# Cross attention and a mixture of experts in one program: TensorE's code for an expert in other bodies, the second product by row halves, and a wait for each weight matrix apart

**Trace summary.** One profiled execution on the slowest core, in us unless ns is written; L12 is line 12 of the kernel. 1 busy time (PEld: TensorE's weight loads), 2 busy tenths in 40 slices (PEclk: granted clock), 3 DMA queues, 4 the chain that ended last, 5 costly groups with the idle time before them and its releaser, 6 DMA issues.

```text
span 1106.7 us, 26236 instructions
## 1 busy us (share of the span) xinstructions
PE 963.5 (87%) x7515; PEld 700.6 (63%) x7515; DVE 710.1 (64%) x1840; ACT 567.8 (51%) x1276; POOL 373.2 (34%) x537
## 2 busy tenths in 40 slices
PE   5578889898898988978899879989989999898995
PEld 4223334344443435857777768878878889787885
DVE  4766777787777745646576656656647667566653
ACT  3125555555555575323443555756646666456652
POOL 5300112244453363137100233534333443344242
PEclk9869999999999998989899989999999999899998
DMA  4534414162552132136644543545224543434232
GB/s 145 138 74 103 95 51 123 52 188 65 128 126 89 60 127 68 59 125 230 220 146 140 157 124 49 135 121 141 39 44 120 145 118 57 120 56 127 39 49 41
DMA packets 107916, 117.16 MB, mean 106 GB/s; under 512 B 20397, under 2 KB 99961, under 8 KB 107649
## 3 DMA queue, kind: packets, MB, share of 16 engines
q1 hardware_dynamic: 87168, 67.97, 22.4%
q0 software_dynamic: 20064, 47.20, 17.5%
q10 hardware_dynamic: 560, 0.53, 0.1%
HBM read 73.91 MB, written 38.87 MB: 102 GB/s over the span
## 4 chain that ended last, share of the span: by engine, by line
PE 41%; issue 5%; DVE 4%; DMA 3%; ACT 1%; SPq 1%; DVEq 1%; ACTq 0%; POOL 0%; POOLq 0%
PE ff_psH L2215 27%; PE ff_psY L2226 13%; PE ff_psX L2200 1%; DVE ff_actf L2423 1%; DMA ff_xrow<-xn 1%; DVE ff_actl L2416 1%; DMA expert_in<-ff_zeros 1%; DMA out_dram<-ff_x 1%; DVE xl L2406 0%; ACT ff_gel L2281 0%; ACT xh L2267 0%; DVE ff_ysb L2488 0%; ACT ff_acth L2276 0%; DMA ff_x<-out_dram 0%; SPq L1958 0%
## 5 line engine op out<-in xcount | busy, mean ns | idle before, releaser
L2215 PE MATMUL ff_psH<-xh,ff_wx 128*128 128x256 f16 (+1 forms) x1872 | 295.8, 268 | 33.6 <-issue 18.5
L2215 PE MATMUL ff_psH<-xl,ff_wx 128*128 128x256 f16 (+1 forms) x936 | 243.3, 268 | 0.0
L1122 DVE TENSOR_REDUCE fast_negm<-fast_psS 128x2 f32<-128x512 f32 x256 | 169.6, 686 | 89.7 <-PE fast_psS L513 87.9
L2215 PEld LDWEIGHTS ff_psH<-xh,ff_wx 128*128 128x128 f16 x1872 | 181.0, 101 | 58.7 <-issue 32.1
L2185 POOL DMA_INDIRECT out_dram<-ff_ysc,ff_trow x78 | 125.5, 1610 | 220.3 <-ACT ff_ysc L2321 199.8
L884 ACT ACTIVATE fast_PT<-fast_psT 128x512 f32<-128x512 f32 x256 | 145.8, 598 | 75.8 <-PE fast_psT L545 75.6
L2423 DVE SCALAR_TENSOR_TENSOR ff_actf<-ff_psH,ff_b1T,ff_gel 128x256 f32<-128x256 f32 (+1 forms) x234 | 105.4, 453 | 111.2 <-ACT ff_gel L2281 108.6
L2281 ACT ACTIVATE ff_gel<-ff_psH,ff_b1T 128x256 f32<-128x256 f32 (+1 forms) x234 | 104.8, 451 | 77.6 <-PE ff_psH L2215 65.3
L2226 PE MATMUL ff_psY<-ff_wx,ff_acth 128*128 128x256 f16 x840 | 139.8, 273 | 0.0
L513 PE MATMUL fast_psS<-fast_Kz,fast_Qs 128*128 128x512 f16 x256 | 101.0, 406 | 28.9 <-DVE fast_negm L1122 21.3
L2276 ACT ACTIVATE ff_acth<-ff_actf 128x256 f16<-128x256 f32 (+1 forms) x282 | 110.4, 391 | 26.6 <-DVE ff_actf L2423 25.9
(11 more groups left out here) (266 smaller groups left out, 1636.9 us busy)
## 6 DMA issues: line engine op xcount, KB each, us to landing
ff_st<-in_L_ffn_We_dram POOLq DMA_DIRECT2D x12, 1536.0 KB, 7.1
ff_xrow<-expert_in SPq DMA_DIRECT2D x41, 256.0 KB, 2.8
ff_st<-in_L_ffn_We_dram POOLq DMA_DIRECT2D x12, 768.0 KB, 8.5
fast_Qs<-qstk SPq DMA_DIRECT2D x48, 128.0 KB
fast_xbuf<-in_x_dram SPq DMA_DIRECT2D x8, 512.0 KB, 5.0
fast_words<-in_mask_BxSxS_bk_dram SPq DMA_DIRECT2D x8, 512.0 KB, 3.9
fast_xres<-in_x_dram SPq DMA_DIRECT2D x8, 512.0 KB, 4.3
out_dram<-fast_x1s SPq DMA_DIRECT2D x8, 512.0 KB, 5.2
```

The costliest lines, as they stand in the source:

```text
L1122: nc.vector.tensor_reduce(negm[:, two(b), t, 2 * p:2 * p + 2], src, AX.X, ALU.max, negate=True).then_inc(sem["max_done"], 1)
L2215: mm = nc.tensor.matmul(psH[j % stage.banks][:, (half + 1) * NB - rows:(half + 1) * NB], a[:, dt, lo:lo + P], x[:, dt, NB - rows:], start= ...
```

**Timings so far.**

| | before |
|---|---|
| time, median of 3 runs | 1101.34 us (1100.3 to 1101.78) |
| the profiled execution's own time | 1108.87 us |
| its span | 1106.7 us |
| TensorE matmul busy | 963.5 us (87%) |
| TensorE weight load busy | 700.6 us (63%) |
| VectorE busy | 710.1 us (64%) |
| ScalarE busy | 567.8 us (51%) |
| GpSimd busy | 373.2 us (34%) |
| mean granted TensorE clock | 0.954 |
| chain that ended last, TensorE's part in it | 41% |

**Task.**

```python
# x: 8 x 512 x 256; first x = x + cross attention (16 heads), then:
def _L0_ffn_ref(x, Ws1, bs1, Ws2, bs2, We1, be1, We2, be2, Wr, br):
    D, E, HS, HR, TAU = 256, 12, 512, 768, 1.5
    def _geglu(h):
        a, g = jnp.split(h, 2, axis=-1)
        return a * jax.nn.gelu(g, approximate=False)
    xf = x.reshape(-1, Dm)                               # 4096 tokens
    ys = _geglu(xf @ Ws1 + bs1) @ Ws2 + bs2              # the shared expert
    logits = (xf @ Wr + br) / TAU
    top_val, top_idx = jax.lax.top_k(logits, 2)
    top_w = jax.nn.softmax(top_val, axis=-1)
    w = jnp.einsum('nke,nk->ne', jax.nn.one_hot(top_idx, E, dtype=x.dtype), top_w)
    h = jnp.einsum('nd,edh->enh', xf, We1) + be1[:, None, :]
    yE = jnp.einsum('enh,ehd->end', _geglu(h), We2) + be2[:, None, :]
    return (ys + jnp.einsum('end,ne->nd', yE, w)).reshape(B, T, Dm)
# x = x + _L0_ffn_ref(layernorm(x), ...)
```

**Patch.** TensorE's bodies for an expert become four: the half body, the first full block, a nested loop for the blocks over three, and a loop of two passes for the last two. The table on the chip gets a third number for this, the blocks over three. The other engines keep their loops. The second product does the first two pairs for both row halves and then the other four pairs for the first half and for the second, with a semaphore step after each half; VectorE's addition, ScalarE's scaling and GpSimd's rows of the output wait for their half alone. TensorE starts an expert's first product after 8 of the 12 weight pieces (the first matrix) and waits for all 12 before the second product. In a body with weight pieces beside it, the last pair's piece comes after the next block's rows are split. (A declaration of the new tile is left out of the diff.)

```diff
--- before.py
+++ after.py
@@ -1828,11 +1828,11 @@
         self.pairs, self.begun = pairs, name == "shared"
         self.banks = 4 if pairs % 4 == 0 else 3
         self.per = dict(x_loaded=16, xT_mm=1, xh=1, xl=1, h_mm=pairs, gelu=pairs, act=pairs, acth=pairs,
-                        actl=pairs, y_mm=1, y_ready=1)
+                        actl=pairs, y_mm=NBT, y_ready=1)
         if name == "shared":
             self.per.update(x1_loaded=16, saved=16)
         else:
-            self.per.update(meta_loaded=16, w_link=1, w_set=1, t_link=3, t_set=1, y_scaled=1, added=16 * NBT)
+            self.per.update(meta_loaded=16, w_link=1, w_set=1, t_link=3, t_set=1, y_scaled=NBT, y_mm=NBT, y_ready=NBT, added=16 * NBT)
         self.ahead = dict(self.per)
         self.passed = passed or ctx.enter_context(nc.semaphore(f"{name}_passed"))
         self.sem = {n: ctx.enter_context(nc.semaphore(f"{name}_{n}")) for n in self.per}
@@ -1847,7 +1847,7 @@
 
 
 SEEN = 4
-PLACE = 64
+PLACE, OVER = 64, 32
 LISTS = [(0, 0), (0, 1), (1, 0), (1, 1), (1, 2), (1, 3)]
 FIRST_LIST = LAST_PIECES
 AFTER_LISTS = FIRST_LIST + len(LISTS) // 2
@@ -1961,15 +1962,16 @@
         return rowmeta[:, bass.ds((n & 1) * NBT, NBT), :]
 
     def place_of(eng, e):
-        value = nc.values_load(place_i[0:1, bass.ds(e, 1)], engines=[eng.engine], min_val=0, max_val=NBLK * PLACE + PLACE - 1,
+        value = nc.values_load(place_i[0:1, bass.ds(e, 1)], engines=[eng.engine], min_val=0, max_val=(NBLK * PLACE + PLACE) * OVER - 1,
                                skip_runtime_bounds_check_because="built on chip from counts whose sum is two rows a token")
-        return value & (PLACE - 1), value >> PLACE.bit_length() - 1
-
-    def experts(eng, before, body, piece=None, halves=True, unrolled=False):
+        rest = value >> OVER.bit_length() - 1
+        return rest & (PLACE - 1), rest >> PLACE.bit_length() - 1, (value & (OVER - 1)) >> 1
+
+    def experts(eng, before, body, piece=None, halves=True, unrolled=False, first=False):
 
         eng.wait_ge(table_ready, 1)
 
-        def one(e, u, units, at, last):
+        def one(e, u, units, at, over, last):
             if before:
                 before(e, u, last)
             n, rest = (units >> 1, units & 1) if halves else ((units + 1) >> 1, 0)
@@ -1987,6 +1989,17 @@
                 with eng.If(rest > 0):
                     body(e, u, nc.s_assert_within(at, 0, NBLK - 1, skip_runtime_bounds_check_because=
                                                   "an expert with rows has a first block"), None, UN)
+            if first:
+                own(0)
+                with eng.If(over > 0):
+                    with eng.Fori(0, -(-(N // NB - few) // few)) as group:
+                        with eng.If(over > group * few):
+                            with eng.Fori(0, few) as t:
+                                with eng.If(over > group * few + t):
+                                    body(e, u, block_at(1 + group * few + t), None, NB)
+                with eng.Fori(1, few) as t:
+                    own(over + t)
+                return
             lead = 0
             if piece and not last:
                 lead = PIECES // EX_PAIRS
@@ -2180,8 +2193,8 @@
             expert.until(pool, "added", of(expert, "added", n), alone=True)
             nc.gpsimd.tensor_copy(trow[:], target[:]).then_inc(expert.sem["t_link"], 1)
             expert.until(pool, "t_link", of(expert, "t_link", n, 3), alone=True)
-            expert.until(pool, "y_scaled", of(expert, "y_scaled", n, 1), alone=True)
             for j in range(NBT):
+                expert.until(pool, "y_scaled", of(expert, "y_scaled", n, j + 1), alone=True)
                 pool.indirect_dma_start(out=out_rows, out_offset=bass.IndirectOffsetOnAxis(ap=trow[:, j:j + 1], axis=0),
                                         in_=ysc[:, j, :], in_offset=None, bounds_check=N - 1,
                                         compute_op=ALU.add).then_inc(expert.sem["added"], 16)
@@ -2201,7 +2214,7 @@
                                              xrow[stage][:, j, dt * P:(dt + 1) * P], keep["ident"][:])
             mm.then_inc(stage.sem["xT_mm"], 1)
 
-        def ffn(stage, m, wa, wb, more, rows=NB):
+        def ffn(stage, m, wa, wb, more, rows=NB, split=0):
             n = stage.pairs
             stage.until(pe, "xl", of(stage, "xl", m, 1))
             for j in range(n):
@@ -2218,14 +2231,19 @@
             if more:
                 row_transposes(*more)
             stage.until(pe, "y_ready", of(stage, "y_ready", m))
-            for j in range(n):
-                stage.until(pe, "actl", of(stage, "actl", m, j + 1))
-                for i in range((NB - rows) // P, NBT):
-                    terms = [(acth, wb[0]), (acth, wb[1]), (actl, wb[0])]
-                    for s, (a, x) in enumerate(terms):
-                        mm = nc.tensor.matmul(psY[i][:, 0:D], a[:, j, i * P:(i + 1) * P], x[:, j, :],
-                                              start=(j == 0 and s == 0), stop=(j == n - 1 and s == 2))
-            mm.then_inc(stage.sem["y_mm"], 1)
+            if split:
+                pe.wait_ge(w_low, split)
+            first = (NB - rows) // P
+            both = 2 if stage is expert else n
+            for i, j in [(i, j) for j in range(both) for i in range(first, NBT)] + [(i, j) for i in range(first, NBT) for j in range(both, n)]:
+                if i == first:
+                    stage.until(pe, "actl", of(stage, "actl", m, j + 1))
+                terms = [(acth, wb[0]), (acth, wb[1]), (actl, wb[0])]
+                for s, (a, x) in enumerate(terms):
+                    mm = nc.tensor.matmul(psY[i][:, 0:D], a[:, j, i * P:(i + 1) * P], x[:, j, :],
+                                          start=(j == 0 and s == 0), stop=(j == n - 1 and s == 2))
+                if j == n - 1:
+                    mm.then_inc(stage.sem["y_mm"], 1 + (i if i == first else 0))
 
         def shared_block(m, more=None):
             ffn(shared, m, s1, s2, more or (shared, m + 1))
@@ -2253,12 +2271,12 @@
         shared_block(NSH - 1, (expert, 0))
 
         def weights_ready(e, u, last):
-            pe.wait_ge(w_low, (e + 1) * PIECES)
+            pe.wait_ge(w_low, e * PIECES + W1COLS // PIECE)
             if not isinstance(e, int):
                 pe.sem_inc(alone, 1)
 
-        experts(pe, weights_ready, lambda e, u, n, beside, rows: ffn(expert, n, w1[u], w2[u], (expert, n + 1), rows),
-                unrolled=True)
+        experts(pe, weights_ready, lambda e, u, n, beside, rows: ffn(expert, n, w1[u], w2[u], (expert, n + 1), rows,
+                                                                   (e + 1) * PIECES), unrolled=True, first=True)
 
     @block.scalar
     def _(act):
@@ -2282,11 +2300,13 @@
                                      bias=gate_bias[:, j:j + 1]).then_inc(stage.sem["gelu"], 1)
                 if j:
                     high(j - 1)
-                if beside:
+                if beside and j < n - 1:
                     beside(j)
             high(n - 1)
             if more:
                 row_high(*more)
+            if beside:
+                beside(n - 1)
 
         def shared_block(m, more=None):
             ffn(shared, m, bs1T[:, SH_PAIRS:], more or (shared, m + 1))
@@ -2297,7 +2317,7 @@
                 if not isinstance(use, int):
                     act.sem_inc(alone, 1)
                 if done is not None:
-                    expert.until(act, "y_mm", done, alone=True)
+                    expert.until(act, "y_mm", of(expert, "y_mm", done), alone=True)
             cols = bass.ds(k * PIECE, PIECE)
             nc.scalar.activation(wx[u][0][:, cols], st[u][:, cols], ACT.Copy).then_inc(w_high, 1)
 
@@ -2314,12 +2334,12 @@
 
         def expert_rows(e, u, n, beside, rows):
             ffn(expert, n, b1T[:, (e * 2 + 1) * EX_PAIRS:], (expert, n + 1), beside, rows)
-            expert.until(act, "y_ready", of(expert, "y_ready", n, 1))
             expert.until(act, "w_set", of(expert, "w_set", n, 1))
             expert.until(act, "added", of(expert, "added", n))
             for j in range(NBT):
-                ins = nc.scalar.activation(ysc[:, j, :], ysb[:, j, :], ACT.Copy, scale=wrow[:, j:j + 1])
-            ins.then_inc(expert.sem["y_scaled"], 1)
+                expert.until(act, "y_ready", of(expert, "y_ready", n, j + 1))
+                nc.scalar.activation(ysc[:, j, :], ysb[:, j, :], ACT.Copy, scale=wrow[:, j:j + 1])\
+                    .then_inc(expert.sem["y_scaled"], 1)
 
         experts(act, None, expert_rows, high_piece, unrolled=True)
 
@@ -2362,7 +2382,9 @@
             nc.vector.tensor_scalar(beyond[:], blocks[:], float(-NB), float(REGION), ALU.mult, ALU.add)
             then(nc.vector.tensor_tensor(first[:], cum[:], blocks[:], ALU.subtract))
             then(nc.vector.scalar_tensor_tensor(beyond[:], change[:], float(-UN), beyond[:], ALU.mult, ALU.add))
```

(21 more changed lines are left out.)

**Effect.** Change in run time: -0.36%.

| | before | after |
|---|---|---|
| time, median of 8 runs each | 1100.61 us (1097.19 to 1101.78) | 1096.03 us (1094.0 to 1098.15) |
| ratio after / before, 95% interval | | 0.9964 (0.995 to 0.9978) |
| span of the profiled execution | 1106.7 us | 1093.0 us |
| matmul busy | 963.5 us | 951.1 us |
| instruction packets of queue q8, and what they carried | 55, 0.90 MB | 67, 1.10 MB |

The kernel became 0.36% faster, about 4 us, where 16 us were forecast. One plain fact is needed to read the traces: the time of the kernel before varies between executions from 1097.2 to 1109.1 us, and its profiled execution (1108.87 us) lies at the upper end. So the two traces differ by 13.7 us where the medians differ by 4.6 us.

A forecast was written before the change was run, and what follows sets the result against it. From 620 us on, the chain of waits was taken as almost wholly TensorE, with every matmul kept, so only gaps could change. 12 + 4 + 2 + 1 - 3 = 16 us gave 1085 us, range 1072 to 1101 us.

The forecast's parts named there:

- gaps that the new bodies remove: TensorE's four gaps where experts without a half body begin cost 24 us together; half was counted as saved, 12 us.
- new jumps: TensorE's skip of the middle body in 11 experts should show little, like the older skip of the group body: -3 us.
- half bodies: Adding the first row half while TensorE does the second brings the gelu 0.5 to 0.8 us sooner, 8 times: 4 us.
- the wait for weights: TensorE's one wait for weights, 6.5 us, loses the four pieces of the second matrix: 2 us.
- the end: The tail of the kernel gains 1 us.
- The strongest counter-case: Each of the 11 new jumps costs a full gap of 5 us and only 12 us come back: about 1138 us.

**Why the prediction was wrong.**

The prediction forecast 1085 us (16 us less) with 12 us from gaps that the new bodies remove, 3 us lost on new jumps, 4 us from half bodies, 2 us from the wait for weights and 1 us at the end. The time was 1096.03 us (1100.61 us before, measured again beside it), a ratio of 0.9964 (0.995 to 0.9978), inside the wide range of 1072 to 1101 us. The direction came out, but the gain was about a quarter of the forecast one.

**The main cause: the new bodies gave back what they saved.** With TensorE's new bodies alone the kernel took 1100.61 us against 1102.04 us (ratio 0.9988, 0.9961 to 1.0014); with everything but the bodies it took 1095.24 us (0.993, 0.9898 to 0.9961). The bodies were forecast to net 9 us and were worth 1.3 us, with an interval from 4.3 us gained to 1.5 us lost. The whole measured gain is in the parts that were forecast to be the smaller ones. TensorE's waits from 520 us on say the same: 41.2 us before, 42.9 us with the bodies alone, 36.5 us with everything but the bodies, 40.0 us with all. Since the place of the code matters (below), these are the worths at one place each; the whole change came to ratios of 0.9964, 0.9928 and 0.9989 in three places, none of them better than the 0.993 without the bodies by more than the noise.

**The step that failed: "the new jump over the middle body should show little, 3 us".** It argued from the jump over the group body ahead of a half body, which showed at most 0.9 us of gap in the one trace of the kernel before that there was. In a second trace of that kernel, with one register operation more for each expert, this very jump left 2.90 us at the tenth expert, which suggests that it had been small only by its place. In the trace after, the jump over the middle body leaves 4.97, 2.16 and 2.27 us at three experts. With the first product behind the longest at 9.70 us instead of 7.86 us, and 0.17 us for each restart (8.03 us for 7.86 us), this is 11.5 us (6.8 + 2.3 + 2.4) where 3 us stood. Another 2.9 us (2.71 and the restart) stand behind the middle body of the fifth expert and are no jump over a body; they are told below with the sixth expert.

**The removed gaps were undercounted.** Half of 24 us was expected. In the traces the four starts of experts without a half body cost 24.1 us above an undisturbed body before (gap plus the slower body) and 3.9 us after, so 20 us went and not 12. It did not help: 20 saved and 14 given back (11.5 and 2.9) leave 6 us in the traces of these two kernels. And 8.7 us of the 24 are bodies at the lower clock, read from an execution that took 1108.87 us, where the timed ones took 1100.61 us; what the lower clock costs in those is not shown.

**What the gaps are.** Queue q8 of the profile, of the kind "instruction", carried packets of 16384 bytes, 67 in the execution after and 55 before: 12 more, with one body more in TensorE's code for each of 12 experts. Over all eight traces they number 55 or 56 with TensorE's old bodies, 67 with the new ones and 68 with the new ones and 86 never-run instructions of TensorE more, while the other instruction queue, q14, has 69 to 72 in all of them, so q8 is read here as TensorE's. How much code a packet holds can be counted in the attention part, which all eight kernels have alike: in the trace after, 15 of them started from 49.2 to 436.1 us, while TensorE did 3621 matmuls and weight loads and 163 semaphore instructions were recorded, 252 instructions for each packet (252 to 254 in the eight traces). The 256 of the expectations is near that. Behind the first full block of the seventh expert such a packet started at 881.63 us, the block ended at 882.50 us and the next began at 884.66 us, 3.0 us after the packet; at the tenth expert the packet started at 998.43 us and the block came at 1001.48 us, again 3.05 us; at the fourth, 733.27 and 736.53 us. The other kernels agree: with 86 never-run instructions ahead the next block came 3.1 to 3.4 us after its packet at the second and ninth expert and 2.5 us at the sixth, in both traces, and without them (the kernel traced again) 3.2 us at all four experts that had a gap. Where the code runs straight on, such a packet showed no cost: one that started at 800.81 us and one at 909.42 us lie inside first products that took 8.03 us, the same as those at 870.10 and at 986.79 us, in which none started. So it seems that what a fetch brings is needed only later there, while a jump over a body (112 matmuls, each with its weight load) needs it at once; this reading is argued from the times.

Hence the cost of a jump depends on where the code lies. Put 86 never-run instructions further on, the same kernel lost its gaps at the fourth, seventh and tenth expert and had 2.6, 2.2 and 5.0 us at the second, sixth and ninth instead, at the same places in two traces. Everything that is executed is the same, so no wait on an engine or on data explains such a move. Timed against its unshifted twin it took 1101.16 us for 1094.9 us (0.05% to 1.0% more); the traces don't show which gaps that difference is made of. Which experts are hit was predicted poorly: the second in one of the two kernels and the eighth in the other were named rightly, and gaps of over 2 us came at two more experts in each that were not named so. The exact rule of the fetch stays open.

**The gap ahead of the sixth expert was something else.** Of 3.71 us before, it had no instruction packet in it or in the 20 us ahead of it (in the second trace one started 1 us ahead, and the gap was as long, 3.85 us). It stands behind the expert with five blocks, where the engines run through the empty rounds of the nested loop (rounds whose condition is false). After, TensorE has those rounds ahead of the last loop. A gap stands there in all five traces with the new bodies, of 2.71 to 2.86 us, without a packet and wherever the code lay, so the rounds are its likely cause, though no run took them away. Meanwhile ScalarE and VectorE still have theirs at the end of the expert: TensorE begins the sixth expert at once, and its fourth pair of tiles then waits 1.87 us for the first gelu, which comes at 827.78 us, 4.4 us after TensorE's start:

```profile
827.78 0.47 ACT L2299 ACTIVATE ff_gel<-ff_psH,ff_b1T 128x256 f32<-128x256 f32 x1 [3.19 <-PE ff_psH L2228]
```

That first product took 9.90 us instead of 7.86 us. Before the change the two delays lay side by side. With the bodies alone, "issue" fell by 5.5 us from 520 us on and the wait for the gated activation rose by 5.8 us (5.8 to 11.6 us). 1.9 us of the rise are this wait; most of the rest is in the half bodies, where gaps that had ended with "issue" now end with the activation.

**The wait for weights: right by itself, lost in the whole.** With the old bodies the split wait shortened the one wait from 6.5 to 4.6 us, as forecast (2 us). With the new bodies the gap at this place is 7.1 us and ends in "issue". VectorE had finished all twelve pieces 1.60 us before TensorE began:

```profile
638.89 1.60 issue
640.49 4.79 PE ff_psH L2228 x48
```

Behind an expert with a single full block the sequencer now jumps over the middle body and twice over the last loop's, and an instruction packet that started at 635.98 us and one at 639.68 us lie in the gap. By the reading above the code is there later than the weights. That this too hangs on the place of the code shows in the other traces with the new bodies: with 86 never-run instructions ahead the gap was 4.6 and 4.5 us and ended with the weights, as with the old bodies, and without them, traced again, it was 8.2 us.

**The half bodies: right in mechanism, and in the trace of the whole change about right in size.** VectorE's addition for the first row half now runs while TensorE is at the second:

```profile
1050.11 0.42 DVE L2514 TENSOR_TENSOR ff_ysb<-ff_psY,ff_b 128x256 f32<-128x256 f32 x1 [0.40 <-PE ff_psY L2243]
1050.57 0.51 ACT L2341 ACTIVATE ff_ysc<-ff_ysb,ff_wrow 128x256 f32<-128x256 f32 x1 [1.59 <-DVE ff_ysb L2514]
1051.42 0.42 DVE L2514 TENSOR_TENSOR ff_ysb<-ff_psY,ff_b 128x256 f32<-128x256 f32 x1 [0.89 <-PE ff_psY L2243]
```

A half body with nothing else in its way takes 7.04 us from the end of the matmuls before it, where the six of before (from the third expert on) took 7.52 to 8.26 us; over these six it is 3.2 us in the traces, 4 us were forecast for eight. With the old bodies it was only 0.4 us over the same six: there gaps of 1.5 and 1.8 us inside two half bodies took its place.

**Two gains that were missed or undersized.** In three shared blocks the second product waited 1.2 us for `actl`, because VectorE did the last pair's extra work before that pair's own subtraction; the change moves this work behind it, and the wait (3.5 us in all) is gone in the whole change and with the old bodies, and is back with the bodies alone. The end, from the last matmul on, took 9.5 us instead of 11.6 us, twice the 1 us forecast, with the first row half's output already on its way. With the old bodies, these and the weights (3.5 + 2.1 + 1.9 = 7.5 us by the traces) come to about the 7.7 us (4.3 to 11.2) that the rest of the change is worth by the medians.

**The strongest counter-case** of the forecast was that each of 11 new jumps costs a full gap of 5 us (about 1138 us; its terms add up to 1137). Only three or four experts were hit at a time, and the change did not turn out slower; but it named the mechanism that decided the size.

**What to carry to other kernels.**

In code with branches, look in the trace at when instruction packets start around each jump, and don't infer from one jump that did not show that the next of the same length will not: here the jump over the same body left between no gap and 5.07 us, and a shift by never-run code, or one more register operation for each expert, moved gaps of 2 to 5 us to other experts. Before crediting the removal of a gap, look at what the other engines do in it; here the sum of all waits did not fall with the new bodies alone (41.2 us before, 42.9 us with them), though "issue" fell by 5.5 us. And test such a change in parts: the part that looked best was worth nothing that could be measured here, and the small ones made the gain.

**What the runs showed of the hardware that was not expected.**

- Instructions that never run moved gaps of 2 to 5 us to other experts, and the time was 0.6% longer with them (1094.9 and 1101.16 us, 0.05% to 1.0%).
- A jump over one body of TensorE's code (112 matmuls with their weight loads) left between no gap and 5.07 us; the three gaps of one kernel repeated to 0.11 us in a second execution of the same code.
- Three times the next matmul came 3.0 to 3.3 us after the start of the packet that it seems to have waited for, though packets took about 1 us (988 ns, 887 ns and 1115 ns for the three).
- Behind gaps of 2.46 us and more the first product mostly took 9.5 to 10.9 us (granted clock 0.73 to 0.83 in the four bodies of the kernel before), behind gaps of 2.16 and 2.27 us 8.03 us. It is no fixed bound: behind gaps of 2.71, 2.81 and 2.86 us, in three traces, it took 8.03 us at a granted clock of 1.00, and at the sixth expert of the kernel with the 86 never-run instructions the first product behind the gap took 9.69 us once (gap 2.23 us) and 8.02 us once (2.34 us).
